# First attention: value products of two groups issued together in every second quarter, a ring of eleven turned chunks, the group of four chunks moved to the front

## The edit

Three things change in the order of the walk. Groups of chunks in a step become 4, 3, 3, 3 in place of 3, 3, 3, 4, with the key chunks reordered so that each quarter still holds two of ScalarE's chunks and the first quarter holds two of VectorE's. Value products are issued in quarters 0 and 2 only, there for the groups of the two quarters before: in quarter 0 groups 2 and 3 of the step before (six chunks), in quarter 2 groups 0 and 1 of the same step (seven chunks). In quarter 0 the fourth chunk is turned, and evicted by VectorE, after the value products. The ring `turned_sb` grows from 8 to 11 chunks. No operation is added or taken away.

```diff
-    ORDER = (0, 1, 8, 2, 3, 9, 4, 5, 10, 6, 7, 11, 12)
-    GROUP = ((0, 3), (3, 6), (6, 9), (9, KT))
+    ORDER = (0, 1, 8, 9, 2, 3, 10, 4, 5, 11, 6, 7, 12)
+    GROUP = ((0, 4), (4, 7), (7, 10), (10, KT))
...
-    NPT = 8
+    NPT = 11
...
             if turn and step < TSTEPS:
-                for pos in range(*GROUP[j]):
+                for pos in range(*GROUP[j])[:TRING]:
                     turn(step * KT + pos)
...
-            if value and 0 < q <= 4 * TSTEPS:
-                was, i = divmod(q - 1, 4)
-                for pos in range(*GROUP[i]):
-                    value(was * KT + pos)
+            if value and q % 2 == 0 and 0 < q <= 4 * TSTEPS:
+                for at in (q - 2, q - 1):
+                    was, i = divmod(at, 4)
+                    for pos in range(*GROUP[i]):
+                        value(was * KT + pos)
+            if turn and step < TSTEPS:
+                for pos in range(*GROUP[j])[TRING:]:
+                    turn(step * KT + pos)
```

## The program it belongs to

```python
q = _split_heads(query @ wq_k + wq_b, H)
k = _split_heads(key_in @ wk_k + wk_b, H)
v = _split_heads(value @ wv_k + wv_b, H)
logits = jnp.einsum('bhqd,bhkd->bhqk', q, k) / jnp.sqrt(jnp.asarray(dh, q.dtype))
neg = (1.0 - mask.astype(q.dtype)) * -1000000000.0
logits = logits + neg[:, None, :, :]
attn = jax.nn.softmax(logits, axis=-1)
attn = attn * group_prob[:, None, :, :]
out = jnp.einsum('bhqk,bhkd->bhqd', attn, v)
out = out.transpose(0, 2, 1, 3).reshape(query.shape[0], -1, H * dh)
return out @ wo_k + wo_b
```

## The kernel as it stood

| what | value |
|---|---|
| time, median of 3 runs | 2962.87 us (2958.94 to 2963.72) |
| the profiled execution: its own time / its span | 2961.28 us / 2958.9 us |
| busy shares of the whole span | PE 85%, DVE 76%, ACT 68%, POOL 54% |
| 1000 to 1400 us, within the first attention | PE 395.59, DVE 359.43, ACT 360.25, POOL 303.18 us busy of 400.00 |
| granted clock there | 1.00 |
| masked units (L1230) that start in 800 to 1300 us | 166, so 12.05 us for a step of four |

### Its profile

How to read it: one execution, slowest core, us unless ns; L and a number is a source line. 1 busy time by engine, 2 the same in 40 slices (tenths; PEclk the granted TensorE clock), 3 DMA queues, 4 the chain that set the end, 5 groups by cost and what they waited for, 6 DMA issues and landing times. The chain is left out here.

```text
span 2958.9 us, 78585 instructions
## 1 busy us (share of the span) xinstructions
PE 2513.8 (85%) x30119; PEld 1677.8 (57%) x30119; DVE 2247.4 (76%) x4695; ACT 2025.5 (68%) x2825; POOL 1585.5 (54%) x984
## 2 busy tenths in 40 slices
PE   6982499999999999999999999648852999999365
PEld 4651277777777777777777777538730233333165
DVE  4764589989889889889888998566664887774465
ACT  3552589999898988989988999417741466666121
POOL 3550577777777777777777777237721010010064
PEclk9995699999999999999999999859975799999678
DMA  5994633233423343334323331211144433320413
GB/s 185 311 291 115 121 85 90 72 79 80 96 69 77 77 96 78 73 83 87 79 69 85 86 83 34 84 49 51 52 121 107 68 68 68 63 52 20 122 40 90
DMA packets 286242, 270.36 MB, mean 91 GB/s; under 512 B 74552, under 2 KB 263576, under 8 KB 285848
## 3 DMA queue, kind: packets, MB, share of 16 engines
q1 hardware_dynamic: 273648, 238.06, 33.0%
q0 software_dynamic: 7168, 14.69, 1.7%
q10 hardware_dynamic: 5056, 12.61, 1.3%
HBM read 189.15 MB, written 75.52 MB: 89 GB/s over the span
## 5 line engine op out<-in xcount | busy, mean ns | idle before, releaser
L1099 POOL TENSOR_TENSOR attention_prob<-attention_prob,attention_side 128x1024 f32<-128x1024 f32 x512 | 1118.9, 2187 | 364.9 <-ACT attention_prob L1192 364.6
L1230 DVE CUSTOM_DVE_ANT_0 attention_prob<-attention_s_ps,attention_away 128x1602 f32<-128x1602 f32 x512 | 935.2, 1827 | 170.5 <-PE attention_s_ps L1142 121.0
L1192 ACT ACTIVATE attention_prob<-attention_prob,attention_lowest 128x1602 f32<-128x1602 f32 x512 | 837.0, 1635 | 129.1 <-DVE attention_lowest L1230 124.8
L1152 PE MATMUL attention_t_ps<-ident,attention_prob 128*128 128x128 f32 (+1 forms) x6656 | 864.4, 278 | 21.5 <-POOL attention_prob L1099 9.1
L1152 PEld LDWEIGHTS attention_t_ps<-ident,attention_prob 128*128 128x128 f32 (+1 forms) x6656 | 716.4, 141 | 218.4 <-issue 179.3
L1203 ACT COPY attention_turned_sb<-attention_t_ps 128x512 f32<-128x512 f32 x1024 | 542.6, 580 | 66.4 <-PE attention_t_ps L1152 66.2
L1166 PE MATMUL attention_o_ps<-attention_turned_sb,attention_values 128*8 128x128 f32 x13312 | 459.1, 273 | 0.0
L1245 DVE TENSOR_TENSOR attention_turned_sb<-attention_t_ps,attention_side_t 128x512 f32<-128x512 f32 (+1 forms) x640 | 426.9, 684 | 20.9 <-PE attention_t_ps L1152 20.9
L1166 PEld LDWEIGHTS attention_o_ps<-attention_turned_sb,attention_values 128*8 128x8 f32 x13312 | 311.7, 89 | 77.0 <-ACT attention_turned_sb L1203 53.5
L837 DVE CUSTOM_DVE_ANT_0 attention1late_waste<-attention1late_a_ps,attention1late_away 128x449 bf16<-128x449 f32 x512 | 298.1, 624 | 57.0 <-PE attention1late_a_ps L709 53.7
L800 ACT ACTIVATE attention1late_prob<-attention1late_b_ps 128x1024 f32<-128x1024 f32 (+1 forms) x256 | 262.1, 1024 | 115.7 <-PE attention1late_b_ps L740 109.0
(11 more groups left out here) (236 smaller groups left out, 2604.3 us busy)
## 6 DMA issues: line engine op xcount, KB each, us to landing
attention_mask<-in_mask SPq DMA_DIRECT2D x32, 800.5 KB, 6.0
k_stack<-context_part SPq DMA_DIRECT2D x48, 400.2 KB, 6.2
attention_side<-in_side SPq DMA_DIRECT2D x32, 512.0 KB, 3.9
v_rows<-context_v_stage SPq DMA_DIRECT2D x16, 832.0 KB, 5.7
attention_values<-v_rows SPq DMA_DIRECT2D x64, 208.0 KB, 2.5
attention_queries<-q_stack SPq DMA_DIRECT2D x64, 192.0 KB, 4.6
context_ctx_t<-in_ctx_t ACTq DMA_DIRECT2D x14, 800.5 KB, 7.7
attention_keys<-k_stack SPq DMA_DIRECT2D x64, 150.2 KB
```

The source lines that it names most:

```text
L1099: nc.gpsimd.tensor_tensor(prob[:, n % NSLOT, 0:GT * P], prob[:, n % NSLOT, 0:GT * P], side[:, qt], ALU.mult).then_inc(weighted, 1)
L1152: last = nc.tensor.transpose(t_ps[0:m, bank, j * P:(j + 1) * P], prob[:, (step * HG + j) % NSLOT, kt * P:kt * P + m], ident[:])
L1192: nc.scalar.activation(prob[:, n % NSLOT], prob[:, n % NSLOT], ACT.Exp, bias=lowest[:, u:u + 1], scale=-1.0, accum_out=total[:, u:u + 1]). ...
L1230: nc.vector.tensor_tensor_reduce(prob[:, n % NSLOT].rearrange("p (a k) -> p a k", a=2), s_ps[:, :, 0:HALF], away[:, qt].rearrange("p (a k) ...
```

## A guess before measuring

TensorE hardly rests, and a second loop through the one score buffer holds odd quarters at 2.68 us or above. Quarters summed to 13.2 us, 1.15 us more a step, times 128 steps +147 us: 3110 us, range 3050 to 3155.

## On the chip

The edit cost 3.8% of the run time.

| | before | after |
|---|---|---|
| time, median (range) | 2960.9 us (2956.09 to 2963.72) | 3071.51 us (3067.89 to 3080.39) |
| ratio of after to before | | 1.0381, 95% interval 1.0359 to 1.0402 |
| a plain step of the first attention, quarters 0 to 3 (starts of scores, medians of 600 to 1600 us) | 2.90 + 2.97 + 2.68 + 3.46 = 12.01 us | 3.92 + 2.79 + 3.55 + 2.65 = 12.91 us |
| a step on average, plain or not (starts of the mask, 600 to 1600 us) | 12.14 us | 13.05 us |

The change costs 110.6 us. A plain step is one without the turn of finished rows and the projection, which come in every fourth. A step is on average 0.91 us longer, which over 128 steps is 116 us, so the loss lies in the first attention. From its first mask to its last the first attention takes 1558.7 us before (311.4 to 1870.1 us) and 1673.3 us after (306.5 to 1979.8 us).

A forecast was written before the change was run, and what follows sets the result against it.

The forecast's parts named there:

- the loop of scores, mask and next scores: First attention, one score buffer: next scores wait for the mask; 0.66 + 1.84 + 0.18 us, 2.68 us a quarter.
- Quarters with value products: First attention, quarters 0 and 2: lengthened by value products at 0.22 us a chunk, to 3.83 and 3.56 us.
- the late turn: Quarter 0, fourth chunk turned after the value products: adds 0.49 us, by a third of the twelve turns.
- Quarters without value products: First attention, odd quarters: TensorE has about 1.9 us to do but waits for the mask, 2.68 us or above.
- the term that was mis-sized: Quarter 1: late chunk's eviction (0.6 us) and collecting (0.29 us) start its mask 0.4 us later; 3.1 us.
- its plain quarters, 13.2 us: First attention, one step after the change: 3.83 + 3.1 + 3.56 + 2.7 us, 1.15 us more than before.
- average step of 12.05 us: First attention before the change: the step length the forecast compared with, including the wait for a bank.
- The forecast's case for a gain: First attention: costlier changes between turns and value products, even quarters 3.3 us, quarter 1 undelayed; step 11.9 us, 2944 us; faster 0.05.

## Looking back

### Why the prediction was right, and which term was mis-sized

The measured change is from 2960.9 to 3071.5 us, 110.6 us or 3.8% slower. The forecast was 3110 us, slower by 147 us, with a range of 3050 to 3155 us.

**The main cause.** In the quarters that lost their value products TensorE waits for VectorE's mask, because the next scores can be written only when the one score buffer has been masked; in 800 to 1300 us the matmuls of the scores waited 45.2 us for it, where it was 0.2 us. In the other quarters, which took over the value products and the fourth turn, TensorE binds. Taking work from a quarter that cannot get below the loop of scores, mask and next scores, and adding it to one that grows, is a loss. The proof: with a mask over half of the columns, 0.98 us in place of 1.83, and all matmuls, exponentials and evictions as large as they were, the changed order takes 2909.5 us and the order before 2908.6 us. The whole difference goes with the mask's length. Of this the changed order gains 162.0 us and the order before 51.0 us, most of that last by a wait for a bank that goes too (its quarter with sixteen turns falls from 3.46 to 3.14 us).

**Which part of the change does it.** None alone. Pairing the value products alone, with the group of four chunks left in quarter 3, costs 19.5 us (2979.2 us): the fourth turn then sits in a quarter that waits anyway. The new groups with the late fourth turn alone, value products in every quarter, save 29.3 us (2930.4 us), as the fourth turn no longer waits for a bank. Together they cost 110.6 us, because the fourth turn moves into quarter 0, one of the two that TensorE already fills. With only the group of four moved to quarter 1 the changed kernel took 2994.6 us, 38.5 us over the 2956.1 us of the kernel before on that chip. With the turn left in quarter 0 but put ahead of the value products it took 3075.6 us. So the quarter counts and not the place in it: placed late, the turn has its eviction hold up the mask of quarter 1; placed early, it waits for a bank in quarter 0, and a plain step takes 12.91 us either way.

**Quarters with value products.** The forecast took the starts of the rows before, one chunk of value products at 0.22 us, and had 3.83 us for quarter 0 and 3.56 for quarter 2. The trace after shows 3.92 and 3.55 us. This step held but for 0.09 us: the late turn, put at 0.49 us as a third of twelve turns, takes 0.59 us to the next scores.

**Quarters without value products.** The forecast said that they cannot fall below the loop of scores, mask and next scores, which it read as 2.68 us. Quarter 3 took 2.64 or 2.65 us in 39 of 57 plain steps and 2.56 us in 18. The loop was there, but its length was read from a quarter in which TensorE itself was the last to be ready: there the next scores came 0.18 us after the mask's read, and where TensorE truly waits they come 0.06 us after it (read ended at 1016.00 us, scores at 1016.06) or about 0.15 us. Why it is now the one and now the other, no run here shows.

**Quarter 1, the term that was mis-sized.** The forecast had 3.1 us: the loop, and a mask that starts 0.4 us later because VectorE first evicts the late chunk (0.6 us) and collects the result (0.29 us). It took 2.79 us. The mask started 0.91 us after the scores, where 0.66 is usual: a delay of 0.25 us, 0.15 less than forecast. VectorE's rows overlap, so that a copy of 0.28 us in the rows delays the next start by only 0.20 us; the rest of the 0.15 us lies in the estimate of 0.4 itself. Another 0.12 us is the loop read too long, as the next scores came 0.06 us after the mask's read here and not 0.18.

**The baseline and the sum.** The forecast set its plain quarters, 13.2 us, against an average step of 12.05 us. That average counted 166 masks in 800 to 1300 us, one of which had begun at 799.15 us. The plain step of before takes 12.01 us, the one with the rows and the projection 12.39 us, and the average is 12.14 us. The plain step of after takes 12.91 us. So a plain step grew by 0.90 us, where the forecast had 1.15 us. The 0.31 us of quarter 1, 40 us over 128 steps, are more than the whole surplus of 36 us (147 less 110.6); the smaller misses partly offset it. One of these was not in the sum at all: with the new order a step with the rows and the projection is 0.60 us longer than a plain one, where it was 0.38 us, 7 us over its 32 times. The forecast's case for a gain, even quarters of 3.3 us and odd ones of 2.68, adds up to 11.96 us and not to 11.9; it did not come about.

**Where the gain went.** TensorE does have fewer changes between turns and value products: without the wait for the mask its plain step is 11.49 us in the changed order and 11.59 us in the old. That is 0.10 us a step, and in the changed kernel the wait for the mask, 0.58 and 0.62 us in two quarters of a plain step, swallows it. Even under the short mask it does not reach the time (2909.5 against 2908.6 us), because in every fourth step the turn of the rows waits for a bank in the changed order, and that step takes 12.51 us in place of 12.17. The Trainium skill's page "TensorEngine Tiling (Array Packing)", section Key Properties, says that a change of tiling mode drains TensorE. No run here shows such a drain by itself: under the short mask, in the order before, the first value product starts 1.46 us after the first of twelve turns and another turn of the same shape 1.42 us after it, 0.04 us apart.

**What stays open.** A second score buffer, which would let TensorE run ahead in the quarters without value products, was not tried: the buffer of scores takes four banks, the turned chunks three and the output one.

### What to carry to other kernels

Before work of an in-order engine is gathered into fewer stages, find for each stage the shortest time that its other loops allow: work taken from a stage that is held by a handshake (here scores, mask, scores at 2.56 to 2.65 us) saves nothing below that time, and the stage that receives it pays in full. Two moves that are harmless or good alone can be bad together when both load the same stage, so sum by stage and not by operation. The extra piece of an uneven split belongs in the stage that waits anyway, where there is one; the fastest order with the full mask, 2930.4 us, gathered nothing and left value products in every quarter.

### What was not expected of the hardware

Successive rows of VectorE overlap: an eviction of 0.69 us, a copy of 0.28 us and the mask started 0.61 and 0.20 us apart, so the distance of starts is the cost, and the sum of durations is too much. Where TensorE was already waiting, the scores of the changed kernel started 0.06 or 0.07 us after the end of the mask's read in 53 of 77 waits in 800 to 1300 us, and 0.14 to 0.16 us after it in the other 24. A mask over half of the columns took 0.98 us against 1.83, so by a straight line through the two, an estimate, about 0.13 us of it does not depend on the columns (2 x 0.98 less 1.83).
